# A 32x32 block of a triangular inverse: a VectorE transposition of the evicted block instead of a product of its own

### Which function is being tuned?

```python
def step(St, inp):
    qt, kt, vt, gt, bt = inp
    St = St * jnp.exp(gt)[..., None]
    err = jnp.einsum('bhk,bhkv->bhv', kt, St)
    St = St + bt[..., None, None] * kt[..., None] * (vt - err)[..., None, :]
    ot = jnp.einsum('bhk,bhkv->bhv', qt, St)
    return (St, ot)
```

### Which lines change?

`inverse_x` and `copy_x` are gone. VectorE transposes the block that ScalarE has evicted for `inverse_xt(5)`, in a new `turn_high_x`, which raises the semaphore that `inverse_p(6)` waits for. In TensorE's order `inverse_xt(5)` takes the place of `inverse_x`, `gate` comes ahead of `inverse_p(6)`, and `inverse_xt(6)` behind `project(0)`. ScalarE's `copy_xt(5)` takes the place of `copy_x`.

```diff
-            def inverse_x(s):
-
-                pe.wait_ge(p_ready, COPIED_LEVELS * s + LOW)
-                for n in range(CH):
-                    mm = pe.matmul(XB[0:HALF, n * BLK:(n + 1) * BLK], X[:, s % 2, 1, n * P:n * P + HALF],
-                                   IP_high[:, n * HALF:n * HALF + BLK], start=True, stop=True)
-                mm.then_inc(x_mm, 1)
...
 # TensorE, slot
+                if back:
+                    gate(b)
                 if outp:
                     inverse_p(6, o)
-                if back:
-                    gate(b)
-                if outp:
-                    inverse_xt(6, o)
                 if front:
                     project(0, f)
                 if outp:
+                    inverse_xt(6, o)
                     turn_k(o)
...
                 if middle:
                     turn_v(m)
                 if back:
-                    inverse_x(b)
+                    inverse_xt(5, b)
                 if middle:
                     pairs_level(0, m)
                 if ahead:
                     decay_projection(a)
-                if back:
-                    inverse_xt(5, b)
-                if ahead:
                     decay_projection(a + 1)
...
 # ScalarE, slot
                 if ahead:
                     decay_exp(a)
                 if back:
-                    copy_x(b)
+                    copy_xt(5, b)
                 if ahead:
                     decay_exp(a + 1)
                 if back:
-                    copy_xt(5, b)
                     minus_last_p(b)
...
 # VectorE
+            def turn_high_x(s):
+
+                dve.wait_ge(xt_ready, COPIED_LEVELS * s + LOW)
+                dve.transpose(X[BLK:HALF, s % 2, 0, :].rearrange("p (n i) -> p n i", n=CH)[:, :, 0:BLK],
+                              X[0:BLK, s % 2, 1, :].rearrange("p (n i) -> p n i", n=CH)[:, :, BLK:HALF]).then_inc(x_high, 1)
...
                     level_kq(6, b)
                 if middle:
                     copy_low(0, m)
+                if back:
+                    turn_high_x(b)
                 if ahead:
                     decay_x(a + 1)
                     decay_x(a + 2)
```

More of the change, by code:

```diff
@@ L196, in attention @@
     f_norm = sb("f_norm", [P, CH])
-    PJ, AB, PB, XB, XTB, MB = bank[0:2], bank[2], bank[4], bank[5], bank[3], bank[6:8]
+    PJ, AB, PB, XTB, MB = bank[0:2], bank[2], bank[4], bank[3], bank[6:8]
     qkv_in = [[sem(f"{x}_in{i}") for i in range(2)] for x in "kqv"]
@@ L218, in attention @@
     b_ready, bh_ready, bt_full = sem("b_ready"), sem("bh_ready"), sem("bt_full")
-    p_mm, p_ready, p_last, x_mm, x_up = sem("p_mm"), sem("p_ready"), sem("p_last"), sem("x_mm"), sem("x_up")
+    p_mm, p_ready, p_last, x_up = sem("p_mm"), sem("p_ready"), sem("p_last"), sem("x_up")
     xt_mm, xt_ready, x_last = sem("xt_mm"), sem("xt_ready"), sem("x_last")
@@ L580, in slot @@
                 a = (t // GROUP + 1) * GROUP
-                if outp:
-                    inverse_p(6, o)
                 if back:
@@ L585, in slot @@
                 if outp:
-                    inverse_xt(6, o)
+                    inverse_p(6, o)
                 if front:
@@ L707, in _ @@
             turn_v(1)
-            inverse_x(0)
+            inverse_xt(5, 0)
             pairs_level(0, 1)
-            inverse_xt(5, 0)
             run_slots(pe, slot, 2)
@@ L787, in spread_x @@
                 op.then_inc(x_spread, 1)
[L789 to L793, removed]
             def copy_xt(l, s):
```

### Where does the old version spend its time?

How to read it: one execution, slowest core, us unless ns; L and a number is a source line. 1 busy time by engine, 2 the same in 40 slices (tenths; PEclk the granted TensorE clock), 3 DMA queues, 4 the chain that set the end, 5 groups by cost and what they waited for, 6 DMA issues and landing times. The chain is left out here.

```text
span 580.8 us, 26541 instructions; the slowest of 8 cores (563.8 to 580.8 us)
## 1 busy us (share of the span) xinstructions
PE 494.6 (85%) x11364; PEld 405.3 (70%) x11364; DVE 390.1 (67%) x1026; ACT 289.8 (50%) x703; POOL 234.3 (40%) x320
## 2 busy tenths in 40 slices
PE   4757989889897989898989897989899879858985
PEld 3646777677686767787878776878677767647763
DVE  1766868887586779687877895777778747132334
ACT  3642546864445466755464665555556444521110
POOL 3041553345354543364555542546355555200000
PEclk9876989999699999899999997999999989677878
DMA  7994011121212111212121111011100000000000
GB/s 174 285 273 112 2 48 41 29 68 30 65 31 76 30 58 29 67 31 67 31 76 32 58 29 58 29 59 31 58 13 21 5 21 3 2 1 2 0 0 19
DMA packets 23541, 30.02 MB, mean 52 GB/s; under 512 B 4672, under 2 KB 16000, under 8 KB 23424
## 3 DMA queue, kind: packets, MB, share of 16 engines
q1 hardware_dynamic: 23424, 28.31, 16.8%
HBM read 28.04 MB, written 0.26 MB: 49 GB/s over the span
## 5 line engine op out<-in xcount | busy, mean ns | idle before, releaser
L1312 POOL TENSOR_TENSOR ksuf<-ksuf,totals 128x256 f32<-128x256 f32 x96 | 69.6, 725 | 194.8 <-PE bank L423 194.8
L1026 DVE SCALAR_TENSOR_TENSOR conv<-bank,conv_all,conv 128x253 f32<-128x253 f32 (+2 forms) x288 | 124.7, 474 | 9.8 <-ACT conv L754 2.2
L369 PE MATMUL bank<-hT,w_qkv 128*128 128x256 f32 x384 | 106.1, 423 | 1.5 <-issue 1.2
L369 PEld LDWEIGHTS bank<-hT,w_qkv 128*128 128x128 f32 x384 | 75.9, 208 | 13.8 <-issue 1.6
L1073 DVE TENSOR_TENSOR kq<-kq,totals 128x512 f32<-128x512 f32 x96 | 73.5, 766 | 15.2 <-PE bank L423 15.1
L423 PE MATMUL bank<-kq,ksuf 128*32 128x32 f32 (+2 forms) x2944 | 69.6, 208 | 9.8 <-issue 7.5
L423 PEld LDWEIGHTS bank<-kq,ksuf 128*32 128x32 f32 (+1 forms) x2944 | 53.4, 118 | 29.0 <-issue 24.4
L754 ACT ACTIVATE conv<-bank,conv_all 128x256 f32<-128x256 f32 x96 | 40.3, 472 | 43.4 <-PE bank L369 43.0
L799 ACT ACTIVATE X_low<-bank 128x64 f32<-128x64 f32 x64 | 14.5, 226 | 65.7 <-PE bank L476 65.6
L476 PE MATMUL bank<-X_low,IP_low 32*32 32x16 f32 x2048 | 31.6, 182 | 14.9 <-issue 9.6
L1092 DVE COPY_PREDICATED low<-masks_low,bank 128x128 f32<-128x128 int32 x80 | 28.1, 351 | 21.8 <-PE bank L423 21.7
(11 more groups left out here) (156 smaller groups left out, 1000.9 us busy)
## 6 DMA issues: line engine op xcount, KB each, us to landing
w_qkv<-in_w_qkv SPq DMA_DIRECT2D x48, 256.0 KB, 3.8
w_o<-in_wo SPq DMA_DIRECT2D x16, 256.0 KB, 2.8
w<-in_w SPq DMA_DIRECT2D x3, 1024.0 KB, 10.6
g_b<-in_g_b SPq DMA_DIRECT2D x16, 128.0 KB, 2.2
f_b<-in_f_b SPq DMA_DIRECT2D x12, 128.0 KB, 3.9
gate_T<-in_gate SPq DMA_DIRECT2D x1, 704.0 KB, 12.2
up_T<-in_up SPq DMA_DIRECT2D x1, 704.0 KB, 11.9
down_T<-in_down SPq DMA_DIRECT2D x1, 640.0 KB, 11.7
```

What stands on the lines that cost most here:

```text
L369: mm = pe.matmul(PJ[i % 2][:, e * S:(e + 1) * S], w_qkv[:, s % 2, i, k, e * HD:(e + 1) * HD], hT[:, k, :], start=(k == 0), stop=(k == KD - 1))
L1026: op = dve.scalar_tensor_tensor(out=acc, in0=PJ[i % 2][:, e * S:(e + 1) * S - back], scalar=conv_all[:, i, head, TAPS - 1 - back:TAPS - ba ...
L1312: pool.tensor_tensor(view, view, right.unsqueeze(2).to_broadcast([P, right.shape[1], m]), ALU.mult).then_inc(ks_up, 1)
```

### How long did it take before?

| | before |
|---|---|
| time, median of 3 runs (lowest to highest), us | 581.88 (580.72 to 582.20) |
| profiled execution: its own time, us | 582.56 |
| profiled execution: span of the slowest core, us | 580.8 |
| spans of the 8 cores, us | 563.8 to 580.8 |
| granted TensorE clock of the slowest core, share of full | 0.917 |
| busy: PE / DVE / ACT / POOL, share of the span | 85% / 67% / 50% / 40% |

### Faster or slower?

New time over old: 1.0243, so slower.

The changed kernel took 596.63 us (median), the kernel before 582.04 us: a ratio of 1.0243, 95% interval 1.0183 to 1.0304, about 14 us slower. The medians are over all executions, while the ratios leave out the slow ones, in which a die took longer at a lower clock. The profiled execution after took 591.73 us, 9 us more than the one before. The median of its eight core spans is 582.9 us against 573.2 us, and every core got longer, by 2.5 to 18.4 us.

What follows compares the result with a forecast made beforehand. The prediction took TensorE's program order to set the time, busy 85% of the span. Eleven steps losing 0.6 us each, less 1 us, gave +5.6 us: 587.5 us, range 582.5 to 592.

Steps and rivals of the forecast that it cites:

- Four products per step leave TensorE, 0.6 us of work: At the head of a step: without inverse_x, xt(5) begins in its place, and about 0.6 us of TensorE work goes.
- The result of the transposition comes 4.5 us after the start of inverse_p(5), and TensorE idles about 1.2 us for it: In front of inverse_p(6): transposition starts at 308.09, result near 308.45; TensorE, done with the gate, idles about 1.2 us.
- turn_k and the next level come 0.8 us later in such a step: Behind the projection, from 309.05 instead of 308.85: xt(6), 0.6 us, now follows it, so turn_k and pairs_level(1) come 0.8 us later.
- inverse_xt(6) had a wait for Pm_last that the projection would cover: At inverse_xt(6), moved behind the projection: its wait for Pm_last is covered by the projection; no separate size given.
- Three steps with decay projections gain 0.3 us each: In three of 16 steps, decay projections in between hide the wait, and each gains some 0.3 us.
- Later waits take up perhaps a quarter: Later in the eleven losing steps: later waits take up perhaps a quarter of the 0.8 us lost.
- Eleven steps: Of 16, those besides three with decay projections and two without convolution; each loses 0.8 us less perhaps a quarter, taken as 0.6.

### Why was the prediction right in its cause and wrong in its size?

The main cause of the loss is TensorE's wait in front of inverse_p(6) for the new transposition, which stands in VectorE's order behind the third convolution, level_kq(6) and copy_low(0): 18.6 us in 12 waits, where there was none of note before. With the transposition alone moved between two taps of that convolution the waits fell to 1.7 us and the time from 1.0243 to 0.9977 of the kernel before (0.9935 to 1.0019). The prediction named this cause. It forecast 587.5 us, in 582.5 to 592, and the measured 596.63 us lies above. The term that failed is what such a step loses: 0.8 us, less a quarter, so 0.6 us, in the forecast; 1.45 us less 0.24 us, so 1.21 us, in the profiled execution.

- *Four products per step leave TensorE, 0.6 us of work.* Right: 128 matmul instructions fewer, 8 in a step, and 7.4 us less busy.
- *The result of the transposition comes 4.5 us after the start of inverse_p(5), and TensorE idles about 1.2 us for it.* The mechanism is right, the size is not: inverse_p(6) began 4.81 us after inverse_p(5), and the wait was 1.53 us. The forecast let the transposition start where level_kq(0) had started, 0.23 us after copy_low(0) began; it started 0.47 us after, when copy_low(0) had ended, and TensorE began 0.14 us after its end.
- *turn_k and the next level come 0.8 us later in such a step.* This is the mis-sized term: 1.20 us in the typical step (6.73 to 7.93 us), and 1.45 us on average (6.76 to 8.21 us). The average is higher because of the clock, which the prediction did not think of: in 9 of the 80 steps the projection behind the wait ran with the granted clock at its lower level for part of the time, and lost 1.3 to 1.7 us more: from inverse_p(6) to turn_k the clock was 0.64 to 0.68 on average in these, and 1.00 in all the others. All nine came behind a wait of 1.89 us, of which there were 16, in two steps of each core; why the clock fell behind nine of them and not behind the other seven is not shown. The Trainium skill, TensorE: Matmul & The Clock Gate, section "What's actually happening", says that the array's clock is gated by how busy the engine has been, to 1.2 GHz from 2.4. The trace agrees: the granted clock was 1.00 before the wait, 0.65 on average in the 4.9 us behind it, then 1.00 again. With TensorE's old order at the head of a slot put back (the gate behind inverse_p(6), inverse_xt(6) ahead of the projection) the waits were 2.6 to 2.95 us, in 65 of 80 steps the clock fell so, and the kernel took 1.0657 of the time of before.
- *inverse_xt(6) had a wait for Pm_last that the projection would cover.* Wrong: the 0.33 us were idle time of the weight load alone, and the products ran on. In the changed kernel, where Pm_last was there 1.4 us earlier, the weight load shows the same 0.33 us. With the old product kept and only this order changed, the kernel took 1.0031 of the time of before (0.9996 to 1.0066), and the step got 0.2 us longer.
- *Three steps with decay projections gain 0.3 us each.* Wrong up to turn_k: they lost 0.85 us (11.06 to 11.91), since ScalarE evicts the block behind a decay_exp there, and the transposition holds up VectorE. With eviction and transposition both early it was 11.23 us. Over whole steps the three took 33.1, 34.0 and 35.6 us before and 33.6, 33.3 and 34.0 after (medians of the cores); so in sum they gave about 2 us back where the forecast had 1, but not on the path that it gave; what the change is worth there stays open.
- *Later waits take up perhaps a quarter.* From turn_k to the next inverse_p(5) the steps got 0.24 us shorter, a sixth of the 1.45 us lost. TensorE's waits put to issue did shrink, from 30 to 22 us on the mean of the cores. But they were 22 us too where the transposition stood early and there was no wait to hide them in, so the wait did not do it.

Eleven steps of 1.45 us less 0.24 make 13.3 us, where the forecast had 6.6. The remaining steps gave some back, and the median core span of the profiled executions grew by 9.7 us. The measured 14 us are over that. The profiled execution was the shortest of the changed kernel's, with a mean granted clock of 0.921 on its slowest core; in the next two by time it was 0.912 and 0.908. That fits a clock that fell more often there, but how many steps ran at its lower level was not recorded, and so this difference of about 4 us stays open.

That the product saved 0.6 us per step and yet nothing is won with the transposition early has its reasons in the step. TensorE's new order took 0.21 us by itself, as the kernel with the old product and this order shows: inverse_xt(6) behind the projection, for one, costs 0.7 us where it cost 0.6 ahead of it. And the transposition lengthens the convolution that the projection waits for: from inverse_p(6) to turn_k it is 3.34 us with the transposition early, 3.11 with the old product. Up to turn_k 0.15 us is left, and no gain outside the interval.

### What carries over to other kernels?

Work taken from one engine and put into another engine's fixed order is worth what its place there allows: look up when its input is ready (here 311.30) and when the engine comes to it (313.23), and put it at the first break after the input. Moving one such call was worth 2.7% of the kernel (1.0243 to 0.9977), four products less were worth nothing that could be measured. An idle time on the weight load's row is not one of TensorE unless the matmul row has it too.

### What did the runs show of the hardware?

- A transposition of 32x128 f32 took 301 ns, one of 128x128 f32 in the same kernel 306 ns: with 128 elements in each partition a quarter of the partitions took the same time, and four 32x32 blocks side by side are one instruction. The Trainium skill, VectorE: DVE Perf Modes, section "The three transpose paths", has 311 ns for 128x128 in bf16, in independent 32x32 blocks. The trace is near that, with 306 ns in f32, and the kernel's four blocks of 32x32 were turned each by itself.
- TensorE's clock fell behind single waits of about 2 us. Behind the 64 waits of 1.5 us in front of inverse_p(6) inverse_p(6) to turn_k always took 3.1 us, behind those of 1.89 us it took 4.4 to 4.8 us in 9 of 16. With the gate and inverse_xt(6) put back between inverse_p(6) and the projection, waits of 2.6 to 2.95 us stood there, and it took 5.5 to 7.0 us instead of 4.1 in 65 of 80. The granted clock averaged 0.55 to 0.72 over those 74 stretches and 1.00 over all the others.
